# The last items of a six-layer stage, written out by hand

## The chip, the cores and the metric

The kernel runs on all 8 cores of one Trainium2 chip. Each core computes 640 positions of a sequence by itself; the cores do not exchange data. The metric is the device time in microseconds (us) of the slowest core. Two of the three runs of the kernel before took 780.01 and 780.16 us, the third 876.04 us; the median is 780.16 us.

## The reference, cut to what matters

The program is a chain of four blocks with a layer norm before and after each. The change lies at the end of the last block (six layers of windowed attention and feed-forward) and in the layer norm behind it:

```python
for i in range(DEPTH):                      # DEPTH = 6
    x = attn_layer(shift_tokens(x), Wqkv[i], q_scale[i], k_scale[i], Wo[i]) + x
    x = ffn_layer(shift_tokens(x), ln_g[i], ln_b[i], W1[i], b1[i], W2[i], b2[i]) + x
...
# attn_layer, after q and k are normalised and rotated: 16 heads, windows of 32 positions
attn = softmax(where(mask, -max, q @ k.T * 8))          # 32 queries against 64 keys
out  = (attn @ v) @ Wo
# ffn_layer
xn = layernorm(x) * g + bln
a, gate = split(xn @ W1 + b1)
x  = (a * gelu(gate)) @ W2 + b2
...
return x0 + layernorm(x)                    # x0: the block's input
```

## The kernel before, in words

**Tiling.** x lies transposed, 128 features on the partitions and 640 positions along the row. A layer is cut into 5 blocks of 128 positions, so six layers are 30 **items**, numbered 0 to 29. An item passes through projection, normalising and rotating, scores, softmax, attention, output product, and feed-forward.

**Order.** `layers_stage` has one table, `STEPS`, with a list of steps for each engine, and each step has a lag. Round m runs a step of lag l for item m - l. So one round works on up to six items at once, each at another step. `steps` runs the rounds 0 to 34 (30 items and the deepest lag, 5). In the rounds from 32 on only the steps of lag 3, 4 and 5 have an item left: the tail of items 27, 28 and 29. That is the drain. Every engine runs its own list in order; steps of different engines are tied by semaphores (`done` waits for one).

**The steps that matter here**, with their lines in the kernel before. *Softmax of an item*: `shift` (VectorE, a half of 8 heads at a time, L1821 row maximum and L1824 subtraction), `exps` (ScalarE, both halves in one instruction, L1829), `sums` (VectorE, L1836 and L1839) and `probs` (GpSimd, L1844). *Attention*: `prob_turn` (TensorE transposes, two halves, L1860), `prob_keep` (ScalarE copies, seen at L1634), `attend` (TensorE, L1875, part 0 for windows 0 and 2, part 1 for windows 1 and 3), `y_keep` (copies of the result: L1637 on VectorE, L1634 on ScalarE). *Output product*: `out` (L1897), 16 heads of 128 columns in four parts; the weights `w_vo` are the product of the value and the output matrices. *Residual*: `residual` (VectorE, L1905), which makes `x_b`. *Feed-forward*: `f_centre`, `f_square`, `f_var`, `f_std`, `f_norm` (its layer norm, L1920 to L1945), `f_up` "f_gates" and "f_values" (L1958), `f_gelu` (L1971), `f_hidden` (L1980), `f_down` (L1989) and `f_out` (L2001), which makes the new `x_a`. All of it is in float32, so each matrix product shows as two passes: the count of TensorE instructions in the profile is twice the products in the code.

**PSUM.** There are 8 banks. The feed-forward of every item uses bank 5 alone: the gates' products stand there, and "f_values" writes over them, so it waits until the gelu has read the gates. Banks 6 and 7 serve transposes, attention and output product.

**ScalarE's tables.** Exp and Ln are in one table set and Gelu in another; `tables` (L1963) loads one, twice an item.

**Final norm.** `norm_pass` (L119 to L176) runs behind the stage, once all 30 items are done: the three chunks of 256, 256 and 128 columns are centred, squared, averaged, and go through Ln, Exp, a multiplication and an addition in turn. SyncE then stores each chunk (L2172). `fill` puts products of no use (L107) into the last item's gaps on TensorE.

Of the kernel before, what the change touches and what calls it, by code (L numbers as in the profile page):

```python
# [1565 lines left out]
def layers_stage(nc, k, dram):  # L1566
# [59 lines left out]
    def skewed(n):  # L1628


        return [(LOWER, blk(n)), (UPPER, slice(blk(n).start + 1, blk(n).stop + 1))]
# [193 lines left out]
                                top.unsqueeze(2).broadcast_to([P, HP, DH]), ALU.subtract).then_inc(S["shifted%d" % wb], 1)  # L1825

    def exps(act, g, n, u):
        done(act, g, "shifted0 shifted1")
        nc.scalar.activation(prob[:, u, :, :], prob[:, u, :, :], ACT.Exp, scale=8.0).then_inc(S["exps"], 1)  # L1829

    def in_rows(g_half):
        return g_half.rearrange("p b (h j) -> p (b h) j", j=DH)

    def sums(dve, g, n, u):
        done(dve, g, "exps")
# [50 lines left out]
    def out(pe, g, n, u, part):  # L1886
# [12 lines left out]
        if part == 3:  # L1899
            ins.then_inc(S["out_done"], 1)  # L1900

    def residual(dve, g, n, u):
        done(dve, g, "out_done")
        for rows, at in skewed(n):
            ins = nc.vector.tensor_tensor(x_b[rows, at], out_bank(u, 6)[rows, 0:BLK], x_a[rows, at], ALU.add)  # L1905
        ins.then_inc(S["xb_ready"], 1)


# [3 lines left out]
        layer = g // NBLK  # L1912
        return S["ffn_loaded%d" % (layer % 2)], 16 * FFN_DMAS * (layer // 2 + 1)

    ffn, late = bank[5], slice(3 * BLK, 4 * BLK)

    def f_centre(pe, g, n, u):
        done(pe, g, "xb_ready")
        done(pe, g - 1, "xa_ready")
        nc.tensor.matmul(ffn[:, 0:BLK], k.centre[:, :], x_b[:, blk(n)], start=True, stop=True).then_inc(S["f_centred"], 1)  # L1920

    def f_square(act, g, n, u):
        done(act, g, "f_centred")
        nc.scalar.activation(f_sq[:, :], ffn[:, 0:BLK], ACT.Square).then_inc(S["f_squared"], 1)

    def f_var(pe, g, n, u):
        done(pe, g, "f_squared")
        nc.tensor.matmul(ffn[:, late], k.mean[:, :], f_sq[:, :], start=True, stop=True).then_inc(S["f_var"], 1)  # L1928

    def f_std(act, g, n, u):  # L1930

        done(act, g, "f_var")
        nc.scalar.activation(f_log[:, :], ffn[:, late], ACT.Ln, bias=k.eps[:, 0:1]).then_inc(S["f_log"], 1)
        done(act, g, "f_log")
        done(act, g - 1, "f_scaled")
# [12 lines left out]
    def f_up(pe, g, n, u, what):

        s = g // NBLK % 2  # L1950
        pe.wait_ge(*ffn_loaded(g))
        if what == "f_gates":
            done(pe, g, "f_normed")
        else:
            done(pe, g, "f_gelu")
        col = FI if what == "f_gates" else 0
        for j, (r, m) in enumerate(FIT):
            ins = nc.tensor.matmul(ffn[0:m, j * BLK:(j + 1) * BLK], w1[:, s, col + r:col + r + m], xn[:, :],  # L1958
                                   start=True, stop=True)
        ins.then_inc(S[what], 1)  # L1960

# [3 lines left out]
    def f_gelu(act, g, n, u):  # L1965
        s = g // NBLK % 2
        act.wait_ge(*ffn_loaded(g))
        done(act, g - 1, "f_hidden")
        done(act, g, "f_gates")
        for j, (r, m) in enumerate(FIT):  # L1970
            ins = nc.scalar.activation(gate[0:m, j, :], ffn[0:m, j * BLK:(j + 1) * BLK], ACT.Gelu,  # L1971
                                       bias=fvec[0:m, s, 6 + j:7 + j])
        ins.then_inc(S["f_gelu"], 1)

    def f_hidden(dve, g, n, u):
        s = g // NBLK % 2
        done(dve, g - 1, "f_down")
        done(dve, g, "f_values f_gelu")
        for j, (r, m) in enumerate(FIT):
            ins = nc.vector.scalar_tensor_tensor(out=hid[0:m, j, :], in0=ffn[0:m, j * BLK:(j + 1) * BLK],  # L1980
                                                 scalar=fvec[0:m, s, 3 + j:4 + j], in1=gate[0:m, j, :],
                                                 op0=ALU.add, op1=ALU.mult)
        ins.then_inc(S["f_hidden"], 1)

    def f_down(pe, g, n, u):
        s = g // NBLK % 2
        done(pe, g, "f_hidden")
        for j, (r, m) in enumerate(FIT):
            ins = nc.tensor.matmul(ffn[:, late], w2[0:m, s, j, :], hid[0:m, j, :], start=(j == 0),  # L1989
                                   stop=(j == 2))  # L1990
        ins.then_inc(S["f_down"], 1)

    def f_out(dve, g, n, u):

        s = g // NBLK % 2
        done(dve, g, "f_down xb_ready")

        done(dve, g + (n < NBLK - 1), "projected3 keys_turned")
        last = g // NBLK == DEPTH - 1
        for rows, at in skewed(n):  # L2000
            ins = nc.vector.scalar_tensor_tensor(out=x_a[rows, blk(n) if last else at], in0=ffn[rows, late],  # L2001
                                                 scalar=fvec[rows, s, 2:3], in1=x_b[rows, at], op0=ALU.add, op1=ALU.add)
        ins.then_inc(S["xa_ready"], 1)


    def fill(pe, g, n, u, times):

        if g == NITEM - 1:
            keep_busy(nc, pe, k.mask[:, 0, :], scores, times)

    STEPS = {
        "tensor": [(attend, 4, 0), (heads_turn, 2, 0), (f_up, 5, "f_gates"), (fill, 5, 4), (heads_turn, 2, 1), (attend, 4, 1),
                   (f_up, 5, "f_values"), (fill, 5, 4), (score, 3, 1), (out, 4, 0), (f_down, 5), (fill, 5, 4), (out, 4, 1), (project, 0, 0),
                   (project, 0, 1), (out, 4, 2), (heads_turn, 2, 2), (out, 4, 3), (heads_turn, 2, 3), (keys_turn, 1),
                   (project, 0, 2), (f_centre, 4), (prob_turn, 3, 0), (project, 0, 3), (prob_turn, 3, 1), (f_var, 4), (fill, 4, 6),
                   (score, 2, 0)],
        "scalar": [(prob_keep, 4, act_copy, 1), (f_std, 5), (tables, 5, "gelu_and_others"), (y_keep, 4, act_copy, 0, 1),
                   (f_gelu, 5), (q_keep, 2, act_copy, 0, 1), (mask_in, 3, 1), (y_keep, 4, act_copy, 1, 1),
# [9 lines left out]
    DEEPEST = 5  # L2028

    def steps(eng, name):  # L2030
        for m in range(NITEM + DEEPEST):
            for step, lag, *how in STEPS[name]:
                g = m - lag
                if 0 <= g < NITEM:
                    step(eng, g, g % NBLK, g % 2, *how)

    def tensor(pe):
        pe.wait_ge(S["const_loaded"], 32)
        keep_busy(nc, pe, k.mask[:, 0, :], bank[4], 8)
        pe.wait_ge(*k.mixed)  # L2040
# [268 lines left out]
```

## Time and profile before

| | us |
|---|---|
| median of 3 runs | 780.16 |
| the profiled execution | 779.73 |
| its span, slowest of 8 cores (core 0) | 778.0 |
| spans of the 8 cores | 776.7 to 778.0 |
| busy in the span: TensorE, ScalarE, VectorE, GpSimd | 729.7, 620.4, 588.3, 445.3 |

The span runs from the first to the last instruction of a core; the profiled execution's own time is 1.73 us longer. Steps of two kernels are told apart by their place in the order, so times below are given from the span's start. Round 32, the first of the drain, begins on TensorE at 738.68 us with `attend` of item 28; from there to the end are 39.3 us. The last instruction of VectorE ends at 775.96 us, and the last store ends the span.

### The profile page before, as it was taken

How to read it: one execution, taken by the hardware profiler on the slowest of the kernel's cores; microseconds unless marked ns; L12 is line 12 of the kernel's file. 1: busy time of each engine (PE TensorE's matmuls, PEld its weight loads, DVE VectorE, ACT ScalarE, POOL GpSimd, SP SyncE). 2: the span in 40 equal slices, each digit the busy share in tenths (PEclk: the TensorE clock that was granted, in tenths of full speed). 3: DMA queues.
4: the chain of work that ended last, by engine and by line, in shares of the span. 5: the costliest groups of instructions: out<-in, count | busy, mean ns of one | idle time of the engine just before them, and what ended most of it. 6: DMA issues, size and time to landing. Idle time of an engine off the chain costs nothing.

```text
span 778.0 us, 16700 instructions; the slowest of 8 cores (776.7 to 778.0 us)
## 1 busy us (share of the span) xinstructions
PE 729.7 (94%) x5948; PEld 532.5 (68%) x5948; DVE 588.3 (76%) x1059; ACT 620.4 (80%) x1191; POOL 445.3 (57%) x276
## 2 busy tenths in 40 slices
PE   8767999997977899999999999999999999999986
PEld 2334777885744577777777777777777777777864
DVE  3897332587858888888888888888888888888442
ACT  5775847785446889889988899899988998999863
POOL 2885021468859676666556686656565686655410
PEclk9999999999999999999999999999999999999999
DMA  7911100002530010012000310013000200000000
GB/s 187 317 58 54 56 0 2 1 1 94 185 109 1 2 55 2 1 56 90 2 1 2 89 58 1 3 55 91 1 1 2 84 1 2 1 2 1 2 2 18
DMA packets 13975, 32.87 MB, mean 42 GB/s; under 512 B 3340, under 2 KB 5932, under 8 KB 12356
## 3 DMA queue, kind: packets, MB, share of 16 engines
q1 hardware_dynamic: 13892, 31.79, 13.1%
q8 instruction: 49, 0.80, 0.4%
q14 instruction: 34, 0.28, 0.1%
HBM read 27.26 MB, written 4.52 MB: 41 GB/s over the span
## 4 chain that ended last, share of the span: by engine, by line
PE 72%; POOL 6%; issue 6%; DVE 3%; ACT 3%; POOLq 0%; DVEq 0%; ACTq 0%
PE banks L1897 13%; PE banks L1664 13%; PE banks L1809 7%; PE banks L1875 7%; PE banks L1759 6%; PE banks L1958 5%; PE banks L522 4%; PE banks L544 4%; PE banks L1860 3%; POOL tap_acc L865 3%; PE banks L1989 2%; POOL qk_rot L1724 1%; POOL qk_rot L1717 1%; PE banks L1740 1%; PE banks L1928 1%
## 5 line engine op out<-in xcount | busy, mean ns | idle before, releaser
L1844 POOL TENSOR_TENSOR prob<-prob,row_inv 128x1024 f32<-128x1024 f32 x30 | 57.1, 1903 | 159.2 <-DVE row_inv L1839 159.2
L1717 POOL TENSOR_TENSOR qk_rot<-qk_rot,rot_b 128x1024 f32<-128x1024 f32 x60 | 142.1, 2369 | 7.8 <-DVE rot_b L1711 7.8
L1724 POOL TENSOR_TENSOR qk_rot<-qk_rot,rnorm 128x1024 f32<-128x1024 f32 x60 | 114.3, 1906 | 27.5 <-ACT rnorm L1688 27.5
L1897 PEld LDWEIGHTS banks<-y_t,w_vo 128*128 128x128 f32 x960 | 118.0, 191 | 15.8 <-issue 13.3
L1897 PE MATMUL banks<-y_t,w_vo 128*128 128x128 f32 x960 | 127.8, 277 | 0.6 <-ACT y_t L1634 0.5
L1664 PE MATMUL banks<-w_qk,x_a 128*128 128x512 f32 x240 | 121.8, 609 | 3.8 <-DVE rot_b L1711 3.7
L1710 DVE TENSOR_TENSOR qk_rot<-banks,rot 128x512 f32<-128x512 f32 x120 | 82.8, 690 | 22.2 <-ACT qk_sq L1670 22.1
L1670 ACT ACTIVATE qk_sq<-banks 128x512 f32<-128x512 f32 x120 | 71.7, 597 | 24.0 <-PE banks L1664 22.7
L1711 DVE TENSOR_TENSOR rot_b<-banks,rot 128x512 f32<-128x512 f32 x120 | 81.6, 680 | 0.0
L1963 ACT ACT_TABLE_LOAD x60 | 77.0, 1283 | 1.1
L1759 PE MATMUL banks<-ident,qk_rot 128*128 128x128 f32 x480 | 73.2, 276 | 2.3 <-issue 1.0
L1677 DVE TENSOR_REDUCE norm_sq<-qk_sq 128x16 f32<-128x1024 f32 x60 | 72.8, 1213 | 0.8
L1634 ACT ACTIVATE q_z<-banks 64x512 f32<-64x512 f32 x120 | 70.5, 588 | 2.9 <-PE banks L1759 1.1
L1759 PEld LDWEIGHTS banks<-ident,qk_rot 128*128 128x128 f32 x480 | 54.5, 141 | 26.6 <-issue 24.1
L1809 PE MATMUL banks<-k_t,q_z 128*64 128x64 f32 x1920 | 69.6, 226 | 2.9 <-ACT banks L1799 2.9
L1809 PEld LDWEIGHTS banks<-k_t,q_z 128*64 128x64 f32 x1920 | 61.3, 138 | 12.5 <-ACT banks L1799 8.2
L1875 PE MATMUL banks<-prob_t,x_keys 64*128 64x512 f32 x240 | 67.7, 641 | 0.8 <-ACT prob_t L1634 0.6
L1958 PEld LDWEIGHTS banks<-xn,w 128*128 128x128 f32 x360 | 42.4, 179 | 25.6 <-issue 25.6
L1664 PEld LDWEIGHTS banks<-w_qk,x_a 128*128 128x128 f32 x240 | 38.9, 192 | 26.9 <-issue 16.6
L1958 PE MATMUL banks<-xn,w 128*128 128x128 f32 x360 | 53.0, 283 | 1.1 <-DVE xn L1945 0.8
L573 ACT ACTIVATE moe_hid<-banks,evec 128x256 f32<-128x256 f32 (+1 forms) x96 | 35.7, 436 | 22.9 <-PE banks L522 21.7
L1634 ACT ACTIVATE y_t<-banks 128x512 f32<-128x512 f32 x90 | 50.5, 595 | 2.8 <-PE banks L1875 1.8
(201 smaller groups left out, 1436.2 us busy)
## 6 DMA issues: line engine op xcount, KB each, us to landing
w_qk<-in_w_qk SPq DMA_DIRECT2D x6, 1024.0 KB, 6.5
vo_mem<-vo_out SPq DMA_DIRECT2D x8, 512.0 KB, 4.1
w_vo<-vo_mem SPq DMA_DIRECT2D x4, 1024.0 KB, 6.1
wv_t<-in_wv_t SPq DMA_DIRECT2D x12, 256.0 KB, 2.9
w_o<-in_w_o SPq DMA_DIRECT2D x12, 256.0 KB, 3.5
w_up<-in_w_up SPq DMA_DIRECT2D x1, 2048.0 KB
w_dn<-in_w_dn SPq DMA_DIRECT2D x1, 2048.0 KB
w<-in_w SPq DMA_DIRECT2D x6, 341.0 KB, 3.3
```

Source lines behind the costliest of these rows:

```text
L1634: return nc.scalar.activation(out, src, ACT.Copy)
L1664: nc.tensor.matmul(bank[j % 2][:, :], x_a[:, blk(n)], w_qk[:, layer % 2, j * BANK:(j + 1) * BANK], start=True, stop=True).then_inc(S["proj ...
L1710: nc.vector.tensor_tensor(by_half(qk_rot[:, u, part]), raw, table(0), ALU.mult)
L1711: nc.vector.tensor_tensor(by_half(rot_b[:, part]), raw[:, :, ::-1, :], table(2 * DH), ALU.mult).then_inc(S["crossed%d" % j], 1)
L1717: nc.gpsimd.tensor_tensor(both, both, rot_b[:, side * INNER:(side + 1) * INNER], ALU.add).then_inc(S["rope%d" % side], 1)
L1724: nc.gpsimd.tensor_tensor(heads, heads, rnorm[:, u, side * HEADS:(side + 1) * HEADS].unsqueeze(2).broadcast_to([P, HEADS, DH]), ALU.mult). ...
L1759: ins = nc.tensor.transpose(turn_bank(u, 1 + j)[:, m * P:(m + 1) * P], qk_rot[:, u, (4 * j + m) * P:(4 * j + m + 1) * P], ident[:, :])
L1809: ins = nc.tensor.matmul(scores[64 * hpl:64 * hpl + 64, (2 * hpp + w2) * 2 * WIN:(2 * hpp + w2 + 1) * 2 * WIN], q_z[:, u, hp, w, :, :].rea ...
L1875: ins = nc.tensor.matmul(out_bank(u, w2)[:, :], x_keys[64 * w2:64 * w2 + 64, g % 3, wb, :], prob_t[64 * w2:64 * w2 + 64, wb, :, :].rearran ...
L1897: ins = nc.tensor.matmul(out_bank(u, 6)[:, 0:BLK], w_vo[:, layer % 2, HP * r + hp, :], y_t[:, i, :], start=(i == 0), stop=(i == HEADS - 1))
L1958: ins = nc.tensor.matmul(ffn[0:m, j * BLK:(j + 1) * BLK], w1[:, s, col + r:col + r + m], xn[:, :], start=True, stop=True)
L1963: act.preload_act_table_set(name)
```

## The change

The rounds of `STEPS` end at 31, and what rounds 32 to 34 did is written out, a list for each engine (`drain_tensor`, `drain_scalar`, `drain_vector`, `drain_gpsimd`). In it, compared with before:

1. Item 29's exp, sum, reciprocal and scaling run in two halves of 8 heads.
2. Item 29's output product runs in two halves of columns: `out_half` 0 makes windows 0 and 2, `out_half` 1 windows 1 and 3. Each is 16 products of 64 columns, into bank 1.
3. Item 29's feed-forward has bank 2 for itself and bank 3 for the values, which then do not wait for the gelu.
4. ScalarE's copy `y_keep` of item 29's first part stands ahead of a table load.
5. The final norm's chunk 0 (items 25 and 26) and chunk 1 (27 and 28) are worked on within the drain, in banks 0 and 5, and chunk 2 at its end, in bank 6.
6. The filling products are 3 and 2 in place of 6, 4, 4 and 4.
7. `out` of item 29 is no longer cut by the `f_down` of item 28, which follows it, as do item 28's values. The order of `f_centre` and `prob_turn` changes, and GpSimd's memset behind item 29 goes.

```diff
     def exps(act, g, n, u):
+        if g == LAST:
+            for wb in range(2):
+                done(act, g, "shifted%d" % wb)
+                nc.scalar.activation(prob[:, u, wb, :], prob[:, u, wb, :], ACT.Exp, scale=8.0).then_inc(S["exps"], 1)
+            return
...
+    def sums_half(dve, g, n, u, wb):
+        rows = slice(wb * HP, (wb + 1) * HP)
+        dve.wait_ge(S["exps"], g + 1 + wb)
+        nc.vector.tensor_reduce(row_sum[:, rows], in_half(prob[:, u, wb, :]), AX, ALU.add).then_inc(S["row_sums"], 1)
+        dve.wait_ge(S["row_sums"], 2 * g + 2 * wb + 1)
+        done(dve, g - 2, "probs")
+        nc.vector.reciprocal(row_inv[:, u, rows], row_sum[:, rows]).then_inc(S["sums"], 1)
...
+    def out_half(pe, g, n, u, wb):
+        layer = g // NBLK
+        done(pe, g, "y_kept%d0 y_kept%d1" % (wb, wb))
+        pe.wait_ge(S["w_vo_loaded%d" % (layer % 2)], 16 * (layer // 2))
+        mine = lambda a: a.rearrange("p (a b q) -> p a b q", b=2, q=WIN)[:, :, wb, :]
+        for i in range(HEADS):
+            hp, r = divmod(i, 2)
+            ins = nc.tensor.matmul(mine(last_out[:, 0:BLK]), w_vo[:, layer % 2, HP * r + hp, :], mine(y_t[:, i, :]),
+                                   start=(i == 0), stop=(i == HEADS - 1))
...
+    def ffn_bank(g):
+        return bank[2] if g == LAST else bank[5]
+    def values_bank(g):
+        return bank[3] if g == LAST else bank[5]
...
         if what == "f_gates":
             done(pe, g, "f_normed")
-        else:
+        elif g < LAST:
             done(pe, g, "f_gelu")
...
+    def drain_tensor(pe):
...
+        at(pe, LAST, prob_turn, 0)
+        at(pe, LAST - 1, f_centre)
+        at(pe, LAST, prob_turn, 1)
+        at(pe, LAST - 1, f_var)
+        z_centre(pe, 0)
+        at(pe, LAST, attend, 0)
+        z_var(pe, 0)
+        at(pe, LAST - 1, f_up, "f_gates")
+        at(pe, LAST, attend, 1)
+        at(pe, LAST, out_half, 0)
+        at(pe, LAST, out_half, 1)
+        at(pe, LAST - 1, f_up, "f_values")
+        at(pe, LAST, f_centre)
+        at(pe, LAST, f_var)
+        at(pe, LAST - 1, f_down)
+        fill(3)
+        at(pe, LAST, f_up, "f_gates")
+        at(pe, LAST, f_up, "f_values")
+        z_centre(pe, 1)
+        at(pe, LAST, f_down)
+        z_var(pe, 1)
+        fill(2)
+        z_centre(pe, 2)
+        z_var(pe, 2)
+    def drain_scalar(act):
...
+        at(act, LAST, exps)
+        at(act, LAST, prob_keep, act_copy, 0)
+        at(act, LAST - 1, f_square)
+        at(act, LAST, prob_keep, act_copy, 1)
+        at(act, LAST - 1, f_std)
+        z_square(act, 0)
+        at(act, LAST, y_keep, act_copy, 0, 1)
+        at(act, LAST - 1, tables, "gelu_and_others")
+        at(act, LAST - 1, f_gelu)
+        at(act, LAST, y_keep, act_copy, 1, 1)
+        at(act, LAST - 1, tables, "natural_log_exp_and_others")
+        z_root(act, 0)
+        at(act, LAST, f_square)
+        at(act, LAST, f_std)
+        at(act, LAST, tables, "gelu_and_others")
+        at(act, LAST, f_gelu)
+        z_square(act, 1)
+        at(act, LAST, tables, "natural_log_exp_and_others")
+        z_root(act, 1)
+        z_square(act, 2)
+        z_root(act, 2)
...
     def steps(eng, name):
-        for m in range(NITEM + DEEPEST):
+        for m in range(NITEM + 2):
```

`z_centre`, `z_square`, `z_var`, `z_root` and `z_scale` are the steps of `norm_pass` for one chunk.

**TensorE, from item 29's second attention part on.** The names are PSUM banks, `y_t` (attention's result), `w_vo`, `hid` and `w` (weights). Before:

```order
L1875 MATMUL banks<-prob_t,x_keys 128x512 [waits y_kept01,y_kept00]
L1875 MATMUL banks<-prob_t,x_keys 128x512
L1958 MATMUL banks<-xn,w 128x128 [waits f_gelu,ffn_loaded1]
L1958 MATMUL banks<-xn,w 128x128
L1958 MATMUL banks<-xn,w 85x128
L1897 MATMUL banks<-y_t,w_vo 128x128 [waits y_kept11,y_kept10,w_vo_loaded1,y_kept01,y_kept00]
L1897 MATMUL banks<-y_t,w_vo 128x128 x3
L1989 MATMUL banks<-hid,w 128x128 [waits f_hidden]
L1989 MATMUL banks<-hid,w 128x128 x2
L1897 MATMUL banks<-y_t,w_vo 128x128 x12
L1920 MATMUL banks<-x_b,centre 128x128 [waits xa_ready,xb_ready]
```

and now:

```order
L1900 MATMUL banks<-prob_t,x_keys 128x512 [waits y_kept01,y_kept00]
L1900 MATMUL banks<-prob_t,x_keys 128x512
L1935 MATMUL banks<-y_t,w_vo 128x2x32 [waits w_vo_loaded1,y_kept01,y_kept00]
L1935 MATMUL banks<-y_t,w_vo 128x2x32 x15
L1935 MATMUL banks<-y_t,w_vo 128x2x32 [waits w_vo_loaded1,y_kept11,y_kept10]
L1935 MATMUL banks<-y_t,w_vo 128x2x32 x15
L2005 MATMUL banks<-xn,w 128x128 [waits f_gelu,ffn_loaded1]
L2005 MATMUL banks<-xn,w 128x128
L2005 MATMUL banks<-xn,w 85x128
L1966 MATMUL banks<-x_b,centre 128x128 [waits xb_ready]
L1974 MATMUL banks<-f_sq,mean 128x128 [waits f_squared]
L2036 MATMUL banks<-hid,w 128x128 [waits f_hidden]
```

The output product (L1897, now L1935) has 32 products of 64 columns where it had 16 of 128. Its first half waits only for the copies of the first attention part, and item 28's values and `f_down` moved behind both.

**TensorE, the end of the program**, from item 29's values on. Before:

```order
L1958 MATMUL banks<-xn,w 128x128 [waits f_gelu,ffn_loaded1]
L1958 MATMUL banks<-xn,w 128x128
L1958 MATMUL banks<-xn,w 85x128
L107 MATMUL banks<-mask 128x512 x4
L1989 MATMUL banks<-hid,w 128x128 [waits f_hidden]
L1989 MATMUL banks<-hid,w 128x128 x2
L107 MATMUL banks<-mask 128x512 x4
L136 MATMUL banks<-x_a,centre 128x256 [waits xa_ready] x2
L136 MATMUL banks<-x_a,centre 128x128 [waits xa_ready]
L140 MATMUL banks<-nsq,mean 128x256 [waits n_sq] x2
L140 MATMUL banks<-nsq,mean 128x128 [waits n_sq]
```

and now, from item 29's gates on:

```order
L2005 MATMUL banks<-xn,w 85x128
L2005 MATMUL banks<-xn,w 128x128 [waits ffn_loaded1]
L2005 MATMUL banks<-xn,w 128x128
L2005 MATMUL banks<-xn,w 85x128
L2065 MATMUL banks<-x_a,centre 128x256 [waits xa_ready]
L2036 MATMUL banks<-hid,w 128x128 [waits f_hidden]
L2036 MATMUL banks<-hid,w 128x128 x2
L2073 MATMUL banks<-nsq,mean 128x256 [waits n_sq]
L107 MATMUL banks<-mask 128x512 x2
L2065 MATMUL banks<-x_a,centre 128x128 [waits xa_ready]
L2073 MATMUL banks<-nsq,mean 128x128 [waits n_sq]
```

The values (L2005 with the wait for `ffn_loaded1` alone) follow the gates without a wait for the gelu. Chunk 1 of the final norm (256 columns at L2065 and L2073) stands around `f_down` (L2036), and behind item 29 only chunk 2 with its 128 columns is left.

**VectorE, item 29's softmax.** `row_sum` and `row_inv` belong to the softmax, `x_a` is item 27's new x. Before:

```order
L1824 TENSOR_TENSOR prob<-banks,row_max 128x512 [waits prob_turned1,shifted]
L2001 SCALAR_TENSOR_TENSOR x_a<-banks,fvec,x_b 64x128 [waits projected,keys_turned,xb_ready,f_down]
L2001 SCALAR_TENSOR_TENSOR x_a<-banks,fvec,x_b 64x128
L1836 TENSOR_REDUCE row_sum<-prob 128x16 [waits exps]
L1839 RECIPROCAL row_inv<-row_sum 128x16 [waits probs,sums]
L1905 TENSOR_TENSOR x_b<-banks,x_a 64x128 [waits out_done]
L1905 TENSOR_TENSOR x_b<-banks,x_a 64x128
```

and now:

```order
L1826 TENSOR_TENSOR prob<-banks,row_max 128x512 [waits prob_turned1,shifted]
L1847 TENSOR_REDUCE row_sum<-prob 128x8 [waits exps]
L1850 RECIPROCAL row_inv<-row_sum 128x8 [waits probs,sums]
L1847 TENSOR_REDUCE row_sum<-prob 128x8 [waits exps]
L1850 RECIPROCAL row_inv<-row_sum 128x8 [waits probs,sums]
L2048 SCALAR_TENSOR_TENSOR x_a<-banks,fvec,x_b 64x128 [waits projected,keys_turned,xb_ready,f_down]
L2048 SCALAR_TENSOR_TENSOR x_a<-banks,fvec,x_b 64x128
L1944 TENSOR_TENSOR x_b<-banks,x_a 64x128 [waits out_done]
L1944 TENSOR_TENSOR x_b<-banks,x_a 64x128
```

The sums are in halves and ahead of `f_out` of item 27.

## Rows read from the trace of the kernel before

**Rows 1.** The page: the span, and TensorE's granted clock in 40 slices, in tenths.

```profile
span 778.0 us, 16700 instructions; the slowest of 8 cores (776.7 to 778.0 us)
...
PEclk9999999999999999999999999999999999999999
```

**Rows 2.** The chain of waits, 748 us to the end (start us, us, what).

```profile
748.09 1.91 POOL prob L1844
...
752.44 1.28 ACT L1963
...
761.75 0.31 DVE x_b L1905
...
764.29 0.31 DVE banks L1942
...
766.20 0.88 ACT gate L1971 x3
...
767.22 0.92 PE banks L1958 x6
...
768.21 0.12 DVE hid L1980
...
775.67 0.29 DVE x_in L174
```

**Rows 3.** The timeline, item 29's softmax and item 28's residual (start us, us, engine, line, operation, [idle before]).

```profile
745.41 1.06 ACT L1829 ACTIVATE prob<-prob 128x1024 f32<-128x1024 f32 x1 [0.60 <-DVE prob L1824]
...
746.50 1.22 DVE L1836 TENSOR_REDUCE row_sum<-prob 128x16 f32<-128x1024 f32 x1
...
748.33 0.59 DVE L1905 TENSOR_TENSOR x_b<-banks,x_a 64x128 f32<-64x128 f32 x2 [0.32 <-PE banks L1897]
```

**Rows 4.** Groups by line and shape (xcount | busy us, mean ns of one | idle before).

```profile
L1717 POOL TENSOR_TENSOR qk_rot<-qk_rot,rot_b 128x1024 f32<-128x1024 f32 x60 | 142.1, 2369 | 7.8 <-DVE rot_b L1711 7.8
...
L865 POOL TENSOR_TENSOR tap_acc<-tap_acc,conv_prod 128x512 f32<-128x512 f32 x24 | 30.5, 1271 | 2.7 <-DVE conv_prod L830 0.4
...
L722 ACT ACTIVATE conv_w<-conv_w 128x496 f32<-128x496 f32 x5 | 3.1, 617 | 1.1 <-DVE conv_w L718 1.0
```

**Rows 5.** The timeline, from item 29's transposes to its output products.

```profile
750.05 1.09 PE L1860 MATMUL banks<-ident,prob 128*128 128x128 f32 x8 [0.58 <-POOL prob L1844]
...
751.92 1.13 PE L1875 MATMUL banks<-prob_t,x_keys 64*128 64x512 f32 x4 [0.56 <-ACT prob_t L1634]
...
753.18 0.68 DVE L1637 COPY y_t<-banks 128x512 f32<-128x512 f32 x1
...
753.73 0.60 ACT L1634 ACTIVATE y_t<-banks 128x512 f32<-128x512 f32 x1
...
754.47 1.13 PE L1875 MATMUL banks<-prob_t,x_keys 64*128 64x512 f32 x4 [0.16 <-ACT y_t L1634]
...
756.93 1.13 PE L1897 MATMUL banks<-y_t,w_vo 128*128 128x128 f32 x8 [0.47 <-ACT y_t L1634]
```

**Rows 6.** The timeline, TensorE: passes of 8 columns, and passes of 128 columns.

```profile
84.66 1.25 PE L505 MATMUL banks<-w_router,x_a 128*128 128x8 f32 x10
...
758.57 2.84 PE L1897 MATMUL banks<-y_t,w_vo 128*128 128x128 f32 x24
```

**Rows 7.** The timeline: item 29's new x, and the final norm's first products.

```profile
770.10 0.71 DVE L2001 SCALAR_TENSOR_TENSOR x_a<-banks,fvec,x_b 64x128 f32<-64x128 f32 x2 [1.03 <-PE banks L1989]
...
770.88 1.35 PE L136 MATMUL banks<-x_a,centre 128*128 128x256 f32 x6
```

**Rows 8.** TensorE in windows (window us: length, busy us, granted clock, DMA share, GB/s).

```profile
178.00:180.00 2.00, 0.71 (x4) 1.00 0.00 0
...
182.00:184.00 2.00, 1.65 (x14) 0.50 0.12 13
```

**Rows 9.** The timeline, TensorE: the same 16 passes at 181 us and at 68 us.

```profile
180.93 1.77 PE L1481 MATMUL banks<-w_o,wv_t 64*128 64x128 f32 x16
...
68.00 1.16 PE L1481 MATMUL banks<-w_o,wv_t 64*128 64x128 f32 x16
```

More of the change, by code:

```diff
@@ L1988, in f_down @@
         for j, (r, m) in enumerate(FIT):
-            ins = nc.tensor.matmul(ffn[:, late], w2[0:m, s, j, :], hid[0:m, j, :], start=(j == 0),
+            ins = nc.tensor.matmul(ffn_bank(g)[:, late], w2[0:m, s, j, :], hid[0:m, j, :], start=(j == 0),
                                    stop=(j == 2))
@@ L2000, in f_out @@
         for rows, at in skewed(n):
-            ins = nc.vector.scalar_tensor_tensor(out=x_a[rows, blk(n) if last else at], in0=ffn[rows, late],
+            ins = nc.vector.scalar_tensor_tensor(out=x_a[rows, blk(n) if last else at], in0=ffn_bank(g)[rows, late],
                                                  scalar=fvec[rows, s, 2:3], in1=x_b[rows, at], op0=ALU.add, op1=ALU.add)
         ins.then_inc(S["xa_ready"], 1)
-    def fill(pe, g, n, u, times):
-        if g == NITEM - 1:
-            keep_busy(nc, pe, k.mask[:, 0, :], scores, times)
+    outs, out_links = k.norm_outs, k.norm_links
@@ new lines, in layers_stage, with z_bare, z_at, z_centre @@
+    k.norm_outs, k.norm_links = outs + NCHUNK, out_links + NCHUNK
+    z_bank = (bank[0], bank[5], bank[6])
+    def z_bare(c):
+        return slice(WINDOW[c][0], sum(WINDOW[c]))
+    def z_at(c):
+        return slice(PAD + WINDOW[c][0], PAD + sum(WINDOW[c]))
+    def z_centre(pe, c):
+        done(pe, NITEM - NBLK + sum(CHUNKS[c]) - 1, "xa_ready")
+        nc.tensor.matmul(z_bank[c][:, 0:WINDOW[c][1]], k.centre[:, :], x_a[:, z_at(c)], start=True, stop=True).then_inc(k.N["n_cen"], 1)
+    def z_square(act, c):
+        act.wait_ge(k.N["n_cen"], outs + c + 1)
+        nc.scalar.activation(k.nsq[:, z_bare(c)], z_bank[c][:, 0:WINDOW[c][1]], ACT.Square).then_inc(k.N["n_sq"], 1)
@@ L2027, in layers_stage, with at @@
     }
-    DEEPEST = 5
+    def at(eng, g, step, *how):
+        step(eng, g, g % NBLK, g % 2, *how)
+    def drain_tensor(pe):
+        fill = lambda times: keep_busy(nc, pe, k.mask[:, 0, :], scores, times)
+        at(pe, LAST - 1, attend, 0)
+        at(pe, LAST - 2, f_up, "f_gates")
+        at(pe, LAST - 1, attend, 1)
+        at(pe, LAST - 2, f_up, "f_values")
+        at(pe, LAST, score, 1)
+        at(pe, LAST - 1, out, 0)
+        at(pe, LAST - 2, f_down)
+        for part in range(1, 4):
+            at(pe, LAST - 1, out, part)
+        at(pe, LAST, prob_turn, 0)
[22 more added lines that the diff above has]
+        z_var(pe, 2)
@@ new lines, in drain_vector @@
+    def drain_vector(dve):
+        at(dve, LAST - 2, f_norm)
+        at(dve, LAST - 1, y_keep, dve_copy, 0, 0)
+        at(dve, LAST, shift, 0)
+        at(dve, LAST - 2, f_hidden)
+        at(dve, LAST, shift, 1)
+        at(dve, LAST, sums_half, 0)
+        at(dve, LAST, sums_half, 1)
+        at(dve, LAST - 2, f_out)
+        at(dve, LAST - 1, residual)
+        at(dve, LAST - 1, f_norm)
+        at(dve, LAST, y_keep, dve_copy, 0, 0)
+        at(dve, LAST, y_keep, dve_copy, 1, 0)
+        at(dve, LAST, residual)
+        at(dve, LAST - 1, f_hidden)
+        at(dve, LAST, f_norm)
+        at(dve, LAST - 1, f_out)
+        z_scale(dve, 0)
+        at(dve, LAST, f_hidden)
+        at(dve, LAST, f_out)
+        z_scale(dve, 1)
+        z_scale(dve, 2)
```

81 lines of the change are left out of this document (63 added, 18 removed).

## The prediction

> **What bounds the kernel now.** I read the page first: the span is 778.0 us and TensorE's granted clock is full in all 40 slices [rows 1]. The rounds before 738.68 us keep their order in the change, so I cost them at nothing and read only the last 39.3 us, by the chain of waits and the timeline. The chain in the drain belongs to no engine: it hands from GpSimd to TensorE, to ScalarE and back, over item 29 [rows 2, 5]. So a step is worth what it costs on item 29's way, and busy shares say nothing here. Item 29's way has three stretches, and I sum by them: up to its `x_b`, ready at 762.06 us (761.75 + 0.31) [rows 2]; from there to its new x, ready at 770.81 us (770.10 + 0.71) [rows 7]; the final norm, from there to 775.96 us (775.67 + 0.29) [rows 2]. Behind that only the last chunk's store is left, which is the same in both kernels, so it cancels.
>
> **Softmax and attention in halves: about 3 us earlier at the start of the output product.** ScalarE's exp takes 1.06 us for 1024 elements [rows 3] and 0.62 us for 496 [rows 4], so the first half, which needs only the first subtraction, uses the 0.60 us that ScalarE idled ahead of the exp [rows 3] and ends at 745.41 - 0.58 + 0.62 = 745.45 us (0.02 of the 0.60 is handover). The sum of 1024 takes 1.22 us [rows 3], a half 0.61 to 0.7, and a reciprocal 0.25; the halves are ready at about 746.5 and 747.4 us. GpSimd's scaling takes 1.91 us for 1024 [rows 2]. For 512 no row has this form: half would be 0.95; another product line goes from 2.37 us to a sum of 1.27 us at 512 [rows 4], a share of 0.54, which gives 1.02. I take 1.02, the halves then end at 747.6 and 748.6 us, against 750.00 before. The second half of the transposes also waits for item 28's residual, which ends at 748.92 us (748.33 + 0.59) [rows 3], so 0.3 us of error in GpSimd's price is covered by that. VectorE does item 27's `f_out` (0.71 us) between the sums and that residual: 747.4 + 0.71 = 748.2, still before 748.33, so the residual is not late. Transposes: first half behind the output product of item 28 at about 748.15, second half behind `f_centre` at about 749.2, so they end at 749.8 against 751.14 us (750.05 + 1.09) [rows 5]. The first attention part moves by the same and, with chunk 0's two centring passes ahead of it, starts at about 750.55, against 751.92.
>
> The second part waited for ScalarE's copy at 753.73, which stood behind a table load of 1.28 us begun at 752.44 [rows 2, 5]. That copy now goes first (751.7 to 752.3), and VectorE's copy is the later one: it started at 753.18 right behind item 28's `f_norm` [rows 5], which hangs on the same ScalarE stretch as the transposes' copies and comes 1.2 us earlier, so it ends at 753.18 - 1.2 + 0.7 = 752.7. So the second part starts at about 752.85 and ends at 753.98 (1.13 us [rows 5]), against 754.47 and 755.60. The first output half needs no copy of the second part, and starts at 753.9; before, the product started at 756.93 [rows 5]. That is 3.0 us.
>
> **The output product in halves of columns gives nearly all of it back.** It has 64 passes in place of 32. A pass of 128 columns costs (2.84 - 1.13) / 16 = 0.107 us (groups of 24 and of 8 passes [rows 5, 6]). What does one of 64 columns cost? The router's product has 8 columns: ten such passes took 1.25 us, and ten of 128 columns would take 1.13 + 2 x 0.107 = 1.34 us [rows 5, 6]. So the number of columns hardly counts; loading the 128 x 128 weights sets the pace. The 64 passes take 1.13 + 56 x 0.107 = 7.1 us, and 0.93 of that, 6.6 us, if they went at the pace of the 8-column ones. From 753.9 they end at 761.0; I take 761.1 for the handovers inside. The second half's copies (ScalarE at about 755.1, VectorE 754.7) are there long before 757.5, when TensorE comes to it. Before, the product ended at 761.41 (758.57 + 2.84), with item 28's `f_down` inside it [rows 6]. Gain of the first stretch: **0.3 us** of 3.0.
>
> The Trainium skill, "TensorE: Matmul & The Clock Gate", section "Back-to-back issue gap", gives N/2.4 + 2.5 ns per warm product, about 60 cycles at N up to 64. By it a 64-column pass would cost an estimated 29 ns, the 64 passes 1.9 us. The section "LDWEIGHTS (loading the stationary operand)" of that page gives columns/1.2 ns, 107 ns for 128, whatever the moving side; the trace agrees with this one.
>
> Moved past item 29: item 28's values and `f_down` now stand behind the halves. The values' 6 passes follow at once (0.65 us of issue), ending TensorE's queue before `x_b` is there at 761.75 (761.1 + 0.65). Item 28's `f_hidden` waits on VectorE behind the residual, its `f_down` runs between item 29's `f_var` and gates while ScalarE does Ln and Exp, about 763.0 to 763.9. Item 29's `f_norm` starts at 764.0 behind `f_hidden` (done 762.7), so item 28 hides in item 29's own waits. Three filling products end near 764.3, gates at 764.9: no cost. If item 28 were 1 us later it would cost what it overlaps.
>
> **Feed-forward with banks of its own.** Before, the values started at 767.22 after the gelu's end at 767.08 and took 0.92, and `f_hidden` started at 768.21 [rows 2]. Now they run under the gelu (0.88 us), and `f_hidden` starts 0.09 behind it: 768.21 - 767.17 = **1.04 us** saved. The two banks serve nobody else by then. The chunk 0 work of ScalarE (a square of 0.4, Ln and Exp of 0.9) fills gaps at 751.2 and 756.4, where ScalarE waits for TensorE's 64 passes anyway. VectorE's two chunk 0 operations (0.9 us) lie in 765.5 to 766.4, under gates and gelu; without that cover they would delay `f_hidden`.
>
> **Final norm.** Before, 775.96 - 770.81 = 5.15 us for three chunks, with 0.07 us of waiting behind filling products [rows 2, 7]. Now only 128 columns are behind item 29. The feed-forward's norm does the same steps on the same size: from `x_b` at 762.06 to the end of its multiplication at 764.60 (764.29 + 0.31), 2.54 us [rows 2]. With 0.03 and an addition of 0.29 it is 2.86. Chunk 1's Ln and Exp end at about 770.1, which is when the chunk 2 square can start, so they hide; two filling products end before item 29's x. Gain: 5.15 - 2.86 = **2.3 us**.
>
> **Sum.** 0.3 + 1.04 + 2.3 = 3.6 us. The profiled execution's own time is 779.73, which goes to 776.1; against the median of 780.16 (0.43 higher) I forecast **776.6 us**, a ratio of 0.995. Terms' ends: the first from -0.4 (8-pass groups' pace of 0.12) to +0.8, the others within 0.3 each, and 0.4 between runs: 775.2 to 777.9.
>
> **The rivals.**
>
> *Half-price passes.* If half the columns cost half (0.055 us a pass), the 64 passes take 3.6 us; the second half starts with its copies at 755.2 and ends at about 757.3, and all behind it moves by a further 3.5 us: 773.1. The router row speaks against it, though it is one group of ten. Chance 0.07.
>
> *Clock lost in the thin end.* The filling falls from 18 products to 5. Around 178 us TensorE was busy 0.71 of 2 us and its clock was 0.50 at 182 us, the lower of its levels, 1.2 GHz of 2.4 [rows 8]. In the changed drain after 762 us TensorE is idle in gaps of 0.4 to 0.9 us, by the times above. If the clock of the slowest core falls there, 16 passes on item 29's way cost 0.1 more each and six groups some 0.1: +2, 778.6. Chance 0.12, within the range.
>
> *Clock lost in the output product, the slower side.* For 7 us TensorE streams half the columns per weight load that it did. If the granted clock falls to 1.2 GHz there, a pass costs up to 0.1 more: 16 passes of another line took 1.77 us at 181 us against 1.16 us at 68 us, and the first were only partly in the lowered clock [rows 9]. The gain of 3.6 us is gone when 36 of the 64 passes run so; with 50, and the drain behind it slow too (+2), it is 776.6 + 5 + 2 = 783.6. Against it: the scores' 64-column passes run in every round and the clock is full in every slice [rows 1], though in far shorter groups. Chance 0.07.
>
> *The halves are dearer for their strided columns.* At 0.165 us a pass the gain is nil, 780.2; no row suggests it. Chance 0.03.
>
> My forecast keeps 0.71. **Range** 774.9 to 778.9: it holds the forecast with its bounds and the thin-end case. A measurement here can tell about 2%, 16 us, from no change, and no case reaches that: within 2% 0.98, faster 0.01, slower 0.01.
>
> **What would show it.** Right: 64 passes of L1935 in about 7.1 us, starting near 753.9 and ending near 761.1; the values of item 29 under its gelu; 2.9 us from item 29's x to VectorE's last instruction; that instruction near 772.3 us. Wrong: a product stretch of 4 us; a granted clock under 1.00 after 750 us; item 28's `f_hidden` or chunk 0's multiplication in front of item 29's `f_norm` or `f_hidden` with item 29's operands already there; the last instruction later than 774 us.

## The result, and the profile after

| | before | changed |
|---|---|---|
| median, us | 780.01 (5 of 6 runs) | 776.70 (6 runs) |
| ratio, 95% interval | | 0.996 [0.9949, 0.9971] |
| profiled execution, us | 779.73 | 776.74 |
| spans of the 8 cores, us | 776.7 to 778.0 | 773.1 to 775.0 |

The change saves 3.3 us, 0.4%. That is clear of the noise and under what counts as faster here (2%). The forecast was 776.6 us. All medians here leave out the runs in which the cores of one die ran at a lower clock and took longer, such as one of 876.04 us before.

The page of the changed kernel is that of core 6, its slowest. First its span and TensorE's clock, in 40 slices of 19.4 us:

```profile
span 775.0 us, 16739 instructions; the slowest of 8 cores (773.1 to 775.0 us)
...
PEclk9999999998999999999999999999999999999999
```

The digit is 9, which means 90% or more, in the last two slices, the drain's, as before [rows 1]. In windows of the trace the clock is 1.00 on all 8 cores from 738 to 772 us, which holds every product of the drain. Its chain of waits from item 29's first attention part to the end (start us, us, what) answers to [rows 2]:

```profile
751.10 1.06 PE banks L1900 x4
752.15 0.63 PE banks L2073 x2
752.78 0.66 PE banks L2005 x6
753.45 1.06 PE banks L1900 x4
754.50 7.29 PE banks L1935 x64
761.79 0.72 PE banks L2005 x6
762.51 0.47 PE banks L1966 x2
...
766.58 0.88 ACT gate L2018 x3
...
767.59 0.12 DVE hid L2027
...
771.10 0.50 PE banks L2073 x2
...
772.69 0.29 DVE x_in L2087
```

What was a chain that handed from engine to engine is TensorE's alone from 751.1 to 763 us: 64 passes of the output product in one piece, 7.29 us, where 32 passes stood around item 28's `f_down`. Behind it the values' products (L2005) are gone from the chain between the gelu (L2018) and `f_hidden` (L2027).

The same core's timeline (start us, us, engine, line, operation), to be read beside [rows 3, 5, 6, 7]:

```profile
744.97 0.69 DVE L1826 TENSOR_TENSOR prob<-banks,row_max 128x512 f32<-128x512 f32 x1
...
745.16 1.16 ACT L1833 ACTIVATE prob<-prob 128x512 f32<-128x512 f32 x2
...
746.83 2.04 POOL L1855 TENSOR_TENSOR prob<-prob,row_inv 128x512 f32<-128x512 f32 x2 [9.85 <-DVE row_inv L1850]
...
748.67 0.59 DVE L1944 TENSOR_TENSOR x_b<-banks,x_a 64x128 f32<-64x128 f32 x2 [0.45 <-PE banks L1922]
...
751.03 1.13 PE L1900 MATMUL banks<-prob_t,x_keys 64*128 64x512 f32 x4
...
752.24 0.68 DVE L1639 COPY y_t<-banks 128x512 f32<-128x512 f32 x1
...
753.38 1.13 PE L1900 MATMUL banks<-prob_t,x_keys 64*128 64x512 f32 x4
...
754.44 1.77 PE L1935 MATMUL banks<-y_t,w_vo 128*128 128x64 f32 x14
754.55 0.69 DVE L1639 COPY y_t<-banks 128x512 f32<-128x512 f32 x1 [1.63 <-PE banks L1900]
```

```profile
761.83 0.59 DVE L1944 TENSOR_TENSOR x_b<-banks,x_a 64x128 f32<-64x128 f32 x2 [6.59 <-PE banks L1935]
...
765.56 1.57 PE L2005 MATMUL banks<-xn,w 128*128 128x128 f32 x12 [0.42 <-DVE xn L1991]
...
766.58 0.87 ACT L2018 ACTIVATE gate<-banks,fvec 128x128 f32<-128x128 f32 x3 [0.71 <-PE banks L2005]
...
769.48 0.71 DVE L2048 SCALAR_TENSOR_TENSOR x_a<-banks,fvec,x_b 64x128 f32<-64x128 f32 x2 [1.03 <-PE banks L2036]
```

Cores reach the drain at different times, up to 2 us apart, so positions are compared from a mark that both kernels have: the start of item 29's second subtraction (`shift`), 744.97 us here. In the kernel before it is this row of its core 0:

```profile
744.63 0.69 DVE L1824 TENSOR_TENSOR prob<-banks,row_max 128x512 f32<-128x512 f32 x1
```

From that mark, in us (on all 8 cores the numbers agree within 0.02, so one stands for all):

| | before | changed | forecast |
|---|---|---|---|
| transposes of item 29 end | 6.51 | 5.28 | 5.2 |
| first attention part starts | 7.29 | 6.06 | 5.9 |
| second attention part starts | 9.84 | 8.41 | 8.2 |
| output product starts | 12.31 | 9.47 | 9.3 |
| output product ends | 16.78 | 16.83 | 16.5 |
| item 29's `x_b` ready | 17.41 | 17.46 | 17.1 |
| item 29's new x ready | 26.19 | 25.22 | 24.8 |
| VectorE's last instruction ends | 31.33 | 28.02 | 27.7 |

The forecast column is the prediction's times less 744.63. Stretch by stretch: up to `x_b` 0.05 us lost, from there to the new x 1.01 us gained (8.77 to 7.76), the final norm 2.35 us gained (5.14 to 2.79); 3.31 us in all, which is the difference of the medians.

### The profile page after: what moved, and what is told of

The parts are those of the page before. It is cut to its first block, busy times and chain, and to the rows that moved or that the text cites. A ratio compares the mean times of both kernels' runs of the same rounds, so it can differ in the third digit from the quotient of the medians.

```text
span 775.0 us, 16739 instructions; the slowest of 8 cores (773.1 to 775.0 us)
## 1 busy us (share of the span) xinstructions
PE 730.5 (94%) x5967; PEld 535.0 (69%) x5967; DVE 589.2 (76%) x1062; ACT 620.6 (80%) x1191; POOL 445.7 (58%) x276
## 4 chain that ended last, share of the span: by engine, by line
PE 79%; POOL 4%; DVE 3%; ACT 2%; issue 2%; POOLq 0%; DVEq 0%; ACTq 0%
PE banks L1922 14%; PE banks L1666 13%; PE banks L1811 8%; PE banks L1900 8%; PE banks L1761 7%; PE banks L2005 6%; PE banks L522 4%; PE banks L544 4%; PE banks L1885 3%; POOL tap_acc L865 3%; PE banks L2036 3%; PE banks L1966 1%; PE banks L1935 1%; PE banks L1974 1%; PE banks L1742 1%
## 5 line engine op out<-in xcount | busy, mean ns | idle before, releaser
L1867 POOL TENSOR_TENSOR prob<-prob,row_inv 128x1024 f32<-128x1024 f32 x29 | 55.2, 1905 | 148.2 <-DVE row_inv L1862 148.2
L1922 PEld LDWEIGHTS banks<-y_t,w_vo 128*128 128x128 f32 x928 | 114.3, 191 | 15.1 <-issue 12.7
L1922 PE MATMUL banks<-y_t,w_vo 128*128 128x128 f32 x928 | 123.8, 277 | 0.1
L1672 ACT ACTIVATE qk_sq<-banks 128x512 f32<-128x512 f32 x120 | 71.7, 597 | 24.8 <-PE banks L1666 20.9
L1761 PEld LDWEIGHTS banks<-ident,qk_rot 128*128 128x128 f32 x480 | 54.7, 142 | 27.7 <-issue 25.2
L1811 PE MATMUL banks<-k_t,q_z 128*64 128x64 f32 x1920 | 69.1, 225 | 2.9 <-ACT banks L1801 2.9
L1811 PEld LDWEIGHTS banks<-k_t,q_z 128*64 128x64 f32 x1920 | 60.8, 138 | 12.6 <-ACT banks L1801 8.3
L2005 PEld LDWEIGHTS banks<-xn,w 128*128 128x128 f32 x360 | 42.5, 179 | 22.9 <-issue 22.9
L2005 PE MATMUL banks<-xn,w 128*128 128x128 f32 x360 | 52.6, 283 | 0.4 <-DVE xn L1991 0.4
```

What stands on the lines that cost most here:

```text
L1761: ins = nc.tensor.transpose(turn_bank(u, 1 + j)[:, m * P:(m + 1) * P], qk_rot[:, u, (4 * j + m) * P:(4 * j + m + 1) * P], ident[:, :])
L1811: ins = nc.tensor.matmul(scores[64 * hpl:64 * hpl + 64, (2 * hpp + w2) * 2 * WIN:(2 * hpp + w2 + 1) * 2 * WIN], q_z[:, u, hp, w, :, :].rea ...
L1922: ins = nc.tensor.matmul(out_bank(u, 6)[:, 0:BLK], w_vo[:, layer % 2, HP * r + hp, :], y_t[:, i, :], start=(i == 0), stop=(i == HEADS - 1))
L2005: ins = nc.tensor.matmul(to[0:m, j * BLK:(j + 1) * BLK], w1[:, s, col + r:col + r + m], xn[:, :], start=True, stop=True)
```

## Experiments

Each kernel but the last undoes or alters one thing in the changed kernel. Their medians carry intervals of about 0.1%, 1 us, so I judge by the drain's length from the mark (changed kernel: 28.02 us), and give the medians beside it. All rows below are of core 0 unless said.

### The output product in one piece

```diff
-        at(pe, LAST, out_half, 0)
-        at(pe, LAST, out_half, 1)
+        at(pe, LAST, out_whole)    # 16 products of 128 columns, behind all four copies
```

> The changed kernel with item 29's output product in one piece again: 16 products of 128 columns (32 passes) into bank 1, behind all four copies. Theory A (a pass costs what its weight load costs, so the halves double the product): the changed kernel's 64 passes took 7.36 us from 754.44 on its core 6. Whole, the product waits for ScalarE's copy at 755.47 and starts at about 755.6, takes 3.7 to 3.8 us and ends at about 759.4 instead of 761.8: 2.4 us faster than the change, about 774.3 us. Theory B (a pass costs by its columns, and the 7.36 us are something else, such as handovers or the copies of the second part): the product ends no earlier, 776.5 to 778 us.

Median 774.11 us, ratio to before 0.9928 [0.9915, 0.9941]; drain 25.75 us, 2.27 us shorter.

```profile
753.94 0.69 DVE L1639 COPY y_t<-banks 128x512 f32<-128x512 f32 x1 [1.63 <-PE banks L1900]
754.26 0.59 ACT L1636 ACTIVATE y_t<-banks 128x512 f32<-128x512 f32 x1
...
755.10 3.81 PE L1946 MATMUL banks<-y_t,w_vo 128*128 128x128 f32 x32 [1.21 <-ACT y_t L1636]
...
758.95 0.59 DVE L1954 TENSOR_TENSOR x_b<-banks,x_a 64x128 f32<-64x128 f32 x2 [4.32 <-PE banks L1946]
```

The product waits for ScalarE's copy (754.26 + 0.59), starts 1.28 us later than in halves (10.75 from the mark against 9.47), and ends 2.27 us sooner (14.56 against 16.83): 32 passes take 3.81 us, 64 took 7.36. All of the 2.27 us arrives at the end. The halves bought 1.28 us of start for 3.55 us of passes.

### The second half with all 128 columns

```diff
         mine = lambda a: a.rearrange("p (a b q) -> p a b q", b=2, q=WIN)[:, :, wb, :]
+        if wb == 1:
+            mine = lambda a: a
```

> The changed kernel with the second half of item 29's output product computing all 128 columns (the same 32 passes, twice the columns; the first half's result is written over with the same values). Theory A (weight load sets the pace): nothing changes, 64 passes in 7.2 to 7.4 us, 776.7 us. Theory B (columns count): the second half takes twice its time, +1.8 us in the passes, 778.5 us. A rival on the strided columns (runs of 32): the second half gets faster than the first, by as much as the stride costs.

Median 776.63 us; drain 28.07 us.

```profile
754.27 7.41 PE L1937 MATMUL banks<-y_t,w_vo 128*128 128x64 f32 x64
```

Half of the passes have twice the columns, in one run instead of strides of 32, and the 64 passes take 7.41 us instead of 7.36. So neither the columns nor the strides are in the price, and a pass costs 0.11 us at 64 columns as at 128. The theory that columns count asked for 1.8 us more. This run changes columns and strides together, so a cheaper stride could hide dearer columns; the whole product speaks against that, with 128 columns in one run at 0.11 us a pass as well.

That a pass pays for loading its weights, and not for something else that is the same for every pass, is argued here and not tried. Two rows of the changed kernel, core 6, fit it (PEld is the loading of weights):

```profile
743.04 1.15 PE L1811 MATMUL banks<-k_t,q_z 128*64 128x64 f32 x32
...
754.43 7.22 PEld L1935 LDWEIGHTS banks<-y_t,w_vo 128*128 128x128 f32 x64 [0.76 <-issue]
```

The 64 loads fill the stretch as the passes do. The scores' passes (L1811) stream 64 columns too, but have 64 columns of weights, and take 0.036 us each (1.15 / 32). They also write the lower and the upper 64 partitions in turn, so they differ in more than the load.

### The values in the gates' bank again

```diff
-        return bank[3] if g == LAST else bank[5]
+        return bank[2] if g == LAST else bank[5]
...
-        elif g < LAST:
+        else:
             done(pe, g, "f_gelu")
```

> The changed kernel with the values of item 29's feed-forward in the gates' bank again, waiting for the gelu. If the 1.0 us of the second stretch comes from this edit: +1.0 us, 777.7 us, with f_hidden starting about 1.1 us behind the gelu's end. If it comes from something else in the stretch (fewer filling products, the order of f_down): no change, 776.7 us.

Median 777.51 us; drain 29.03 us, 1.01 us longer.

```profile
765.20 0.87 ACT L2018 ACTIVATE gate<-banks,fvec 128x128 f32<-128x128 f32 x3 [0.72 <-PE banks L2005]
...
766.21 0.90 PE L2005 MATMUL banks<-xn,w 128*128 128x128 f32 x6 [1.14 <-ACT gate L2018]
...
767.21 0.86 DVE L2027 SCALAR_TENSOR_TENSOR hid<-banks,fvec,gate 128x128 f32<-128x128 f32 x3 [1.64 <-PE banks L2005]
```

The values' 6 passes stand between the gelu (765.20 + 0.87) and `f_hidden` (767.21) again: 1.14 us from the one's end to the other's start, 0.14 in the changed kernel (767.45 to 767.59 above). The whole gain of the second stretch is this edit.

### The final norm behind item 29

```diff
-        z_centre(pe, 0)
         at(pe, LAST, attend, 0)
-        z_var(pe, 0)
...
         at(pe, LAST, f_down)
-        z_var(pe, 1)
         fill(2)
-        z_centre(pe, 2)
-        z_var(pe, 2)
+        for c in range(NCHUNK):
+            z_centre(pe, c)
+        for c in range(NCHUNK):
+            z_var(pe, c)
```

and the same on ScalarE and VectorE.

> The changed kernel with the final norm's three chunks all behind item 29 again. If the norm's placing gives 2.3 us at the end and costs 0.3 us in the attention part (chunk 0's averaging product stands ahead of item 28's gates and so of the second attention part): x_b about 0.3 us earlier, the norm 5.1 us instead of 2.8, together +2.0 us, 778.7 us. If chunk 0's work costs nothing there: +2.3 us, 779.0 us.

Median 778.13 us; drain 29.65 us, 1.63 us longer. The norm takes 4.50 us (before 5.14, changed 2.79), and `x_b` is 0.08 us earlier than in the changed kernel.

```profile
768.56 0.71 DVE L2048 SCALAR_TENSOR_TENSOR x_a<-banks,fvec,x_b 64x128 f32<-64x128 f32 x2 [1.03 <-PE banks L2036]
...
768.79 1.25 PE L2065 MATMUL banks<-x_a,centre 128*128 128x256 f32 x6
...
773.48 0.29 DVE L2087 TENSOR_TENSOR x_in<-nout,x_in 128x128 f32<-128x128 f32 x1
```

The expectation missed twice. Chunk 0's work costs the attention part 0.08 us, not 0.3. And the norm does not go back to 5.14: its first centring product starts at 768.79, before item 29's x is ready at 769.27, because each chunk now waits for its own items alone, where the old pass waited for all 30. So of the norm's 2.35 us, 1.71 come with doing chunks 0 and 1 inside the drain. The other 0.64 remain in this kernel: they come with the narrower wait, and with two filling products ahead of the norm in place of four, behind which the old pass started 0.07 us late (770.81 to 770.88).

### The softmax in one piece

```diff
-        at(dve, LAST, sums_half, 0)
-        at(dve, LAST, sums_half, 1)
         at(dve, LAST - 2, f_out)
+        at(dve, LAST, sums)
...
-        at(pool, LAST, probs_half, 0)
-        at(pool, LAST, probs_half, 1)
+        at(pool, LAST, probs)
```

and `exps` in one instruction.

> The changed kernel with item 29's exp, sum, reciprocal and scaling in one piece each again. If the halves bring the transposes forward by about 1.3 us and all of it goes through to the output product, because its 64 passes start right behind the second attention part: +1.3 us, 778.0 us. If the halves' gain is hidden (item 28's residual or the copies set the pace): under +0.4 us, 776.7 to 777.1 us.

Median 778.12 us; drain 29.74 us, 1.72 us longer.

```profile
748.14 1.90 POOL L1862 TENSOR_TENSOR prob<-prob,row_inv 128x1024 f32<-128x1024 f32 x1 [11.45 <-DVE row_inv L1857]
...
750.81 0.60 PE L1878 MATMUL banks<-ident,prob 128*128 128x128 f32 x4
...
751.45 0.60 ACT L1636 ACTIVATE prob_t<-banks 128x512 f32<-128x512 f32 x1
...
751.61 0.49 PE L1967 MATMUL banks<-f_sq,mean 128*128 128x128 f32 x2 [0.19 <-ACT f_sq L1963]
...
752.46 0.70 PE L1893 MATMUL banks<-prob_t,x_keys 64*128 64x512 f32 x2
```

All of it goes through, as the first theory said, and 0.4 more than its 1.3 us. The transposes end 1.45 us later (6.73 from the mark); the attention part starts 1.72 later (7.78), because item 28's averaging product (L1967) now waits 0.19 us for ScalarE's square. With chunk 0's centring behind it, it holds TensorE until 0.41 us past the copy's end (752.05 to 752.46). In the changed kernel those two follow the transposes without a wait, and the attention part starts 0.15 us behind the copy.

### ScalarE's copy behind the table load

```diff
-        at(act, LAST, y_keep, act_copy, 0, 1)
         at(act, LAST - 1, tables, "gelu_and_others")
+        at(act, LAST, y_keep, act_copy, 0, 1)
```

> The changed kernel with ScalarE's copy of item 29's first attention part behind the table load again. If that copy then is the last thing the second attention part waits for: the load takes 1.28 us from about 752.2, the copy ends at about 754.1 instead of 752.8, and the second attention part starts at 754.2 instead of 753.4: +0.9 us, 777.6 us. If TensorE's queue (chunk 0's averaging, item 28's gates) sets that start anyway: 0 us.

Median 777.20 us; drain 28.44 us, 0.43 us longer: half of what was expected.

```profile
751.33 1.28 ACT L2010 ACT_TABLE_LOAD   x1
...
752.62 0.60 ACT L1636 ACTIVATE y_t<-banks 128x512 f32<-128x512 f32 x1
...
753.37 1.13 PE L1900 MATMUL banks<-prob_t,x_keys 64*128 64x512 f32 x4 [0.35 <-ACT y_t L1636]
```

The load does not wait for the first attention part, the copy did: the load starts at 751.33, as soon as ScalarE's square is done, and not at about 751.8 where I had put it. The copy then ends at 753.22 and the second attention part starts at 753.37, 8.84 from the mark against 8.41.

### No filling products

```diff
-        fill(3)
...
-        fill(2)
```

> The changed kernel without its last 5 filling products. If they keep the granted clock up: a clock under 1.00 in the last 10 us of some cores, 6-pass groups up to 0.7 us longer, +0.5 to +2 us, 777.2 to 778.7 us. If the remaining products are enough: 776.7 us and a clock of 1.00 after 755 us.

Median 777.12 us, ratio to before 0.9964 [0.9951, 0.9977], which overlaps the changed kernel's. The drain is 28.02 us on seven cores and 28.33 on core 2. Core 2, TensorE in windows (length, busy, granted clock, DMA share, GB/s), and one row of its timeline:

```profile
768.00:770.00 2.00, 1.37 (x8) 1.00 0.15 52
770.00:772.00 2.00, 1.29 (x4) 0.79 0.00 0
```

```profile
771.17 0.80 PE L2073 MATMUL banks<-nsq,mean 128*128 128x128 f32 x2 [0.37 <-ACT nsq L2069]
```

The granted clock fell on one core, to 0.50, the lower level of 1.2 GHz, just as chunk 2's averaging product began, which took 0.80 us instead of 0.49. That is the thin-end rival, but seen only without filling, on one core of eight, and for 0.31 us. The other seven ran the same drain and kept 1.00 until their last product, so what picks the core stays open.

### A version that beats both

The whole product, chunk 0's averaging product moved into the wait for the copies, and ScalarE's last copy ahead of item 28's gelu:

```diff
+        at(pe, LAST - 1, f_up, "f_gates")
+        at(pe, LAST, attend, 1)
         z_var(pe, 0)
-        at(pe, LAST - 1, f_up, "f_gates")
-        at(pe, LAST, attend, 1)
-        at(pe, LAST, out_half, 0)
-        at(pe, LAST, out_half, 1)
+        at(pe, LAST, out_whole)
...
+        at(act, LAST, y_keep, act_copy, 1, 1)
         at(act, LAST - 1, f_gelu)
-        at(act, LAST, y_keep, act_copy, 1, 1)
```

> Theory A put to use: the changed kernel with the output product whole, chunk 0's averaging product moved behind the second attention part (into the wait for the copies), and ScalarE's last copy ahead of item 28's gelu. The second attention part then starts about 0.25 us earlier, the copies are done at about 755.0 instead of 755.5, the product runs from 755.1 to 758.9: 2.9 to 3.1 us faster than the change, 773.7 us, and 0.5 us faster than the kernel with only the whole product. If moving the averaging product gains nothing, 774.1 us; if item 28's later gelu delays its values and with them item 29's centring, 774.3 us or more.

Median 773.96 us, ratio to before 0.9920 [0.9906, 0.9935]; drain 25.42 us, 2.60 us shorter than the changed kernel's and 0.33 shorter than with the whole product alone.

```profile
752.17 1.13 PE L1900 MATMUL banks<-prob_t,x_keys 64*128 64x512 f32 x4
...
753.35 0.60 ACT L1636 ACTIVATE y_t<-banks 128x512 f32<-128x512 f32 x1 [0.38 <-PE banks L1900]
753.35 0.69 DVE L1639 COPY y_t<-banks 128x512 f32<-128x512 f32 x1 [1.55 <-PE banks L1900]
...
754.25 3.81 PE L1946 MATMUL banks<-y_t,w_vo 128*128 128x128 f32 x32 [0.32 <-DVE y_t L1639]
```

The two copies run side by side, and the product starts at 754.25, behind VectorE's (754.04). The second attention part starts 8.33 us from the mark against 8.41, so moving the averaging product gave 0.07 us of the 0.25 expected. The rest I put on the copy's place, which no run tried alone. The medians of these two versions do not tell them apart, the drains do.

## Why the prediction was right, and where it was not

**The bound.** That the drain is a chain over item 29, cut at its `x_b` and its new x, held: both undone edits and faster versions moved the end by what they moved the stretch.

**Softmax and attention in halves.** Forecast 3.0 us for the start of the product, measured 2.84 (12.31 to 9.47). The undone halves gave 1.72, the undone copy 0.43. With the whole product's wait for the copies (1.28) they make 3.43, more than 2.84, so they overlap and do not add. The misses are small and of one sign: transposes 0.1 late, attention 0.15, second part 0.2. The softmax itself was on time: GpSimd's second half ended 3.90 us from the mark (746.83 + 2.04), forecast 3.97. One wait was named wrongly. I had the second attention part wait for VectorE's copy; that copy was done at 752.92 (752.24 + 0.68), and the part started at 753.38, because chunk 0's averaging product and item 28's gates stood ahead of it on TensorE (752.15 to 753.45 in the chain).

**The output product in halves.** This is the step on which the forecast rested. That a pass costs the same at half the columns is shown by two runs: the same time at twice the columns, and 2.27 us back with half the passes. That the weights' loading is what it costs is argued, as said above. Its size was the term that missed: 7.1 us forecast at 0.107 us a pass, measured 7.36 us, 0.112 a pass after the last one's own 0.28. With the late start that turned a gain of 0.3 us into a loss of 0.05. The Trainium skill ("TensorE: Matmul & The Clock Gate", "Back-to-back issue gap") gives N/2.4 + 2.5 ns for one product by itself, and about 81 ns at 128 columns for a stream in which each product loads its weights. The prediction's estimate of 29 ns took the first figure for such a stream; measured here are 112 ns at 64 columns and 114 ns at 128, in the whole product. The Trainium skill's 107 ns for loading 128 columns ("LDWEIGHTS (loading the stationary operand)" on that page) is within 5% of the 112.

**Item 28 behind item 29.** Hidden, as forecast: item 28's values stood in the chain for 0.72 us at 761.79, and `f_centre` came 0.06 us after `x_b` (762.42 to 762.48), as before, so they cost nothing.

**Feed-forward.** Forecast 1.04 us, measured 1.01, and 1.01 by the undone edit.

**Final norm.** Forecast 2.86 us behind item 29's x, measured 2.79. The gain's size was right, its source half seen: I put all of it on doing the chunks early, and 0.64 us of it are the narrower wait and the fewer filling products.

**The rivals.** Half-price passes: fallen, by the changed kernel's 64 passes and by the wide half (its further 3.5 us should be 3.8 by its own times, 757.3 against 761.1). The clock lost in the output product: not seen, 1.00 on all cores from 752 to 762 us. The dearer strided columns: fallen, since half of the passes without strides changed nothing. The clock lost in the thin end: seen once, without filling products.

The forecast came within 0.1 us of the median. A part of that is luck: the drain's gain was 3.3 us, not 3.6, and the median of before that I started from was 0.15 us above the later one.

## What to carry to other kernels

Cut a product by what its passes cost, not by its columns: where a pass costs the same at 64 columns as at 128, halves of columns double the time, and an earlier start must buy more than that. At the end of a program write the last item's order for its latency, give it PSUM banks of its own so that products need not wait for a reader, and let each part of a following pass wait for its own input alone. Compare such small edits from a mark inside the trace: lengths there agreed within 0.03 us on 8 cores, one core whose clock fell aside, where medians leave 1 us open.

## What the runs showed of the hardware

The drain takes the same time on every core, but over all these kernels cores come to it at 742.8 to 746.4 us. The time of the slowest core is thus in part the luck of an earlier stretch. In the changed kernel cores 1, 4, 6 and 7 have a granted clock of 0.50 to 0.66 in the window from 180 to 184 us and come to the mark at 744.4 to 745.0 us; the other four have 1.00 there and come at 743.1 to 743.6. The lowered clock is not the whole of it: in the kernel before, the cores with it come at 744.0 to 744.6 and the others at 743.4 to 744.1. In the kernel with the whole product, core 1 was 2.3 us behind core 2. TensorE in windows, core 1 and then core 2:

```profile
180.00:184.00 4.00, 3.25 (x25) 0.68 0.00 0
184.00:188.00 4.00, 4.00 (x22) 0.50 0.47 131
```

```profile
180.00:184.00 4.00, 4.00 (x32) 0.57 0.05 11
184.00:188.00 4.00, 2.65 (x24) 1.00 0.42 150
```

Both granted clocks fall in the window from 180 us, after one of 4 us in which TensorE was busy for 2.74 and 2.41 us; core 1's stays at 0.50 for the next 4 us, core 2's is back at 1.00. The kernel before does the same at that place [rows 8, 9]. What decides which core is hit was not tried. It is worth up to 3 us of this kernel's time (743.4 to 746.4 us at the mark in that execution), as much as the whole change.
